# Cross attention: the first weight tile of each group is transposed by DMA, through GpSimd, instead of by TensorE

**Profile.** How to read it: one execution, slowest core, us unless ns; L and a number is a source line. 1 busy time by engine, 2 the same in 40 slices (tenths; PEclk the granted TensorE clock), 3 DMA queues, 4 the chain that set the end, 5 groups by cost and what they waited for, 6 DMA issues and landing times.

```text
span 641.5 us, 11718 instructions
## 1 busy us (share of the span) xinstructions
PE 626.4 (98%) x3870; PEld 556.2 (87%) x3870; DVE 486.6 (76%) x1059; ACT 439.2 (68%) x1129; POOL 74.2 (12%) x93
## 2 busy tenths in 40 slices
PE   8989998999999999999999999999999999999997
PEld 7778877899889998898888988889888988889886
DVE  4768877778878788777887688777887687876884
ACT  3767776757777677666777577776776677766771
POOL 5230001400022000210004000130002100040000
PEclk9999999999999999999999999999999999999999
DMA  6021255332424224162310312120120311100001
GB/s 193 23 63 28 63 134 120 92 106 64 89 66 107 75 55 113 43 159 44 68 49 17 88 39 40 42 55 31 38 63 16 86 38 38 41 4 11 14 13 43
DMA packets 53053, 39.66 MB, mean 62 GB/s; under 512 B 36294, under 2 KB 50322, under 8 KB 53010
## 3 DMA queue, kind: packets, MB, share of 16 engines
q1 hardware_dynamic: 52722, 38.12, 24.8%
q10 hardware_dynamic: 288, 0.98, 0.4%
HBM read 27.15 MB, written 11.93 MB: 61 GB/s over the span
## 4 chain that ended last, share of the span: by engine, by line
PE 85%; DVE 8%; ACT 3%; issue 2%; DMA 1%; DVEq 0%; ACTq 0%; SPq 0%
PE tbank L679 17%; PE ring L551 9%; PE pv L748 9%; PE pv L749 9%; PE pv L750 9%; PE ring L552 9%; PE ring L553 9%; PE ring L759 4%; DVE mx L902 3%; DVE wt_lo L1032 2%; PE tbank L681 2%; ACT weights L786 1%; ACT wt_hi L872 1%; PE ring L559 1%; PE ring L592 1%
## 5 line engine op out<-in xcount | busy, mean ns | idle before, releaser
L872 ACT ACTIVATE wt_hi<-tbank 128x512 fp32r<-128x512 f32 (+1 forms) x312 | 181.7, 583 | 172.6 <-PE tbank L679 115.8
L902 DVE TENSOR_REDUCE mx<-ring 128x1 f32<-128x512 f32 (+1 forms) x309 | 193.7, 652 | 89.0 <-PE ring L553 88.6
L1032 DVE TENSOR_TENSOR wt_lo<-tbank,wt_hi 128x512 fp32r<-128x512 f32 (+3 forms) x312 | 189.8, 621 | 34.2 <-ACT wt_hi L872 34.0
L786 ACT ACTIVATE weights<-ring,neg_max 128x512 f32<-128x512 f32 (+1 forms) x309 | 200.7, 660 | 0.4
L679 PEld LDWEIGHTS tbank<-ident,weights 128*128 128x128 f32 (+1 forms) x1144 | 136.1, 140 | 53.8 <-issue 16.9
L679 PE MATMUL tbank<-ident,weights 128*128 128x128 f32 (+1 forms) x1144 | 176.8, 271 | 5.8 <-DVE wt_lo L1032 4.6
L551 PE MATMUL ring<-ctxT_hi,q_hi 128*128 128x512 f32 (+2 forms) x309 | 138.1, 447 | 1.6 <-DVE xT_lo L918 1.6
L748 PE MATMUL pv<-wt_hi,ctx_hi 128*128 128x384 f32 (+1 forms) x341 | 125.9, 369 | 0.0
L552 PE MATMUL ring<-ctxT_lo,q_hi 128*128 128x512 f32 (+2 forms) x309 | 117.9, 382 | 0.0
L553 PE MATMUL ring<-ctxT_hi,q_lo 128*128 128x512 f32 (+2 forms) x309 | 117.5, 380 | 0.0
L749 PE MATMUL pv<-wt_hi,ctx_lo 128*128 128x384 f32 (+1 forms) x341 | 116.9, 343 | 0.0
(11 more groups left out here) (126 smaller groups left out, 465.2 us busy)
## 6 DMA issues: line engine op xcount, KB each, us to landing
q_hi<-q_store_hi SPq DMA_DIRECT2D x28, 200.0 KB, 3.9
q_lo<-q_store_lo SPq DMA_DIRECT2D x28, 200.0 KB, 4.2
ctx_in<-in_ctx_dram SPq DMA_DIRECT2D x7, 704.0 KB
recip_rows<-recip_line SPq DMA_DIRECT2D x24, 192.0 KB, 4.3
q_store_hi<-stage SPq DMA_DIRECT2D x16, 200.0 KB, 2.9
q_store_lo<-stage SPq DMA_DIRECT2D x16, 200.0 KB, 3.8
q_store_hi<-stage SPq DMA_DIRECT2D x16, 150.0 KB, 2.6
q_store_lo<-stage SPq DMA_DIRECT2D x16, 150.0 KB, 3.0
```

Source lines behind the costliest of these rows:

```text
L786: done = act.activation(weights[:, t % 2, START[c]:START[c] + WIDTH[c]], src[:, 0:WIDTH[c]], ACT.Exp, bias=neg_max[:, t:t + 1], accum_out= ...
L872: act.activation(wt_hi[g % 2][:, CS * c:CS * c + CS, at:at + r], tbank[k % TBANKS][:, :, 0:r], ACT.Copy).then_inc(wt_hi_done, 1)
L902: dve.tensor_reduce(mx[:, t, c:c + 1], src[:, 0:WIDTH[c]], AX.X, ALU.max).then_inc(chunk_max, 1)
L1032: done = dve.tensor_tensor(wt_lo[g % 2][:, part, at:at + r], tbank[k % TBANKS][:, 0:n, 0:r], wt_hi[g % 2][:, part, at:at + r].bitcast(F32) ...
```

**Old kernel.**

- time, median of three runs: 643.33 us
- time of the profiled execution: 643.25 us
- its span in the trace: 641.5 us
- TensorE matmuls (PE) busy: 626.4 us, 98%
- TensorE weight loads (PEld) busy: 556.2 us, 87%
- VectorE (DVE) busy: 486.6 us, 76%
- ScalarE (ACT) busy: 439.2 us, 68%
- GpSimd (POOL) busy: 74.2 us, 12%
- chain that ended last, by engine: PE 85%, DVE 8%, ACT 3%, issue 2%, DMA 1%

**Reference program.**

```
# x (8, 100, 128), ctx (8, 1444, 128), 16 heads, all float32
qh = (x @ W_qs).reshape(B, Lq, 16, 64)
kh = (ctx @ W_ks).reshape(B, 1444, 16, 64)
vh = (ctx @ W_vs).reshape(B, 1444, 16, 64)
attn = softmax(einsum('bqhd,bkhd->bhqk', qh, kh) / 8)
out = einsum('bhqk,bkhd->bqhd', attn, vh).reshape(B, Lq, 1024) @ fc_w + fc_b
return layernorm(out + x) * ln_g + ln_b
```

**Change tried.** The first tile of each group (in the first batch only of the groups that begin with tiles 3, 6 and 9) is not transposed by TensorE. GpSimd copies its weights, taken as pairs of 16-bit words, into a tile with all low words and a tile with all high words, in four parts of three slots; SyncE issues a DMA transpose of each part; GpSimd joins the words again; ScalarE copies the high half and GpSimd subtracts the low half, both from SBUF. The last 36 keys stand several times in the weights, as before; VectorE subtracts their low half. GpSimd's context halves of a batch are made between these parts. The number of product slots in each tile step is changed, and the loop over batches 4 to 6 is written out. To make room, `attended` takes the place of `A`, and the result that of `x_in`.

```diff
-PRODUCT_SLOTS = [4, 4, 4, 5, 3, 4, 4, 4, 4, 3, 3, 2, 4]
+PRODUCT_SLOTS = [6, 3, 3, 6, 3, 3, 6, 3, 3, 4, 3, 2, 3]
...
+PARTS = 4
+PS = SLOTS // PARTS
+HALVES_BUFS, TURNED_BUFS, JOINED_BUFS = 3, 2, 2
...
+    def by_dma(kind):
+        return [group.start for group in GROUPS if kind or group.start]
+
+    def by_pe(kind):
+        return [t for t in range(TILES) if t not in by_dma(kind)]
...
-        weights = sb("weights", [P, 2, P * FULL + STACK])
+        weights = sb("weights", [P, 2, P * SLOTS])
+        halves = [sb(f"halves{i}", [P, 2, PS * P], U16) for i in range(HALVES_BUFS)]
+        turned_halves = [sb(f"turned{i}", [P, 2 * PS, P], U16) for i in range(TURNED_BUFS)]
+        joined = [sb(f"joined{i}", [P, PS, P]) for i in range(JOINED_BUFS)]
...
-        def batches(eng, body):
-
-            for b in range(LOOP):
-                body(b, b)
-            with eng.Fori(LOOP, B - 1) as b:
-                body(b, LOOP)
+        def batches(body):
+
+            for b in range(B - 1):
+                body(b, min(b, LOOP))
             body(B - 1, LAST)
...
+            def turn_parts(n, first_of_all):
+
+                for p in range(PARTS):
+                    sp.wait_ge(halved, n * PARTS + (p + 1))
+                    if p >= TURNED_BUFS or not first_of_all:
+
+                        sp.wait_ge(joined_done, n * PARTS + (p + 1 - TURNED_BUFS))
+                    sp.dma_start_transpose(turned_halves[p % TURNED_BUFS][:, :, :],
+                                           halves[p % HALVES_BUFS][:, :, :].rearrange("p h k -> p (h k)"))\
+                      .then_inc(turned_done[p % TURNED_BUFS], 16)
+
             def body(b, kind):
                 for t in range(TILES):
+                    if t in by_dma(kind):
+                        turn_parts(dma_tile(b, kind, t), kind == 0 and t == by_dma(0)[0])
...
+            def halve(b, n, t, p, first_of_all):
+
+
+                last_chunk = (P * PS * (p + 1) - 1) // (CS * P)
+                pool.wait_ge(exp_done, b * NC + (CHUNKS * t + last_chunk + 1))
+                if p >= HALVES_BUFS:
+
+                    q = p - HALVES_BUFS
+                    pool.wait_ge(turned_done[q % TURNED_BUFS], n * 32 + (q // TURNED_BUFS + 1) * 16)
+                elif not first_of_all:
+                    q = max(q for q in range(PARTS) if q % HALVES_BUFS == p)
+                    pool.wait_ge(turned_done[q % TURNED_BUFS], n * 32 + ((q // TURNED_BUFS + 1) * 16 - 32))
+                words = weights[:, t % 2, P * PS * p:P * PS * (p + 1)].bitcast(U16)
+                pool.tensor_copy(halves[p % HALVES_BUFS][:, :, :], words.rearrange("p (k h) -> p h k", h=2))\
+                    .then_inc(halved, 1)
+
+            def join(n, p, first_of_all):
+
+                pool.wait_ge(turned_done[p % TURNED_BUFS], n * 32 + (p // TURNED_BUFS + 1) * 16)
+                if p >= JOINED_BUFS or not first_of_all:
+
+                    pool.wait_ge(dma_lo_done, n * PARTS + (p + 1 - JOINED_BUFS))
+                    if p == (PARTS - 1) % JOINED_BUFS:
+                        pool.wait_ge(dma_rest_done, n)
+                words = joined[p % JOINED_BUFS][:, :, :].rearrange("p s r -> p (s r)").bitcast(U16)
+                pool.tensor_copy(words.rearrange("p (k h) -> p h k", h=2),
+                                 turned_halves[p % TURNED_BUFS][:, :, :].rearrange("p (h s) r -> p h (s r)", h=2))\
+                    .then_inc(joined_done, 1)
+
+            def low_part(n, t, p):
+
+                g = group_of(t)
+                count = min(PS, FULL - PS * p)
+                slots = slice(PS * p, PS * p + count)
+                pool.wait_ge(dma_hi_done, n * PARTS + (p + 1))
+                pool.tensor_tensor(wt_lo[g % 2][:, slots, 0:P], joined[p % JOINED_BUFS][:, 0:count, :],
+                                   wt_hi[g % 2][:, slots, 0:P].bitcast(F32), ALU.subtract).then_inc(dma_lo_done, 1)
...
+                for t in by_dma(kind):
+                    n, first_of_all = dma_tile(b, kind, t), first and t == by_dma(0)[0]
+                    for p in range(PARTS):
+                        halve(b, n, t, p, first_of_all)
+                    if t == 0:
+                        context_halves(b, 0, first)
+                    join(n, 0, first_of_all)
+                    join(n, 1, first_of_all)
+                    low_part(n, t, 0)
+                    if t == 0:
+                        context_halves(b, 1, first)
+                    join(n, 2, first_of_all)
+                    low_part(n, t, 1)
+                    join(n, 3, first_of_all)
+                    low_part(n, t, 2)
+                    low_part(n, t, 3)
+                    if t == 0:
+                        context_halves(b, 2, first)
...
-                            pe.wait_ge(wt_lo_done, b * NC + CHUNKS * (GROUPS[g].start - 1) + c + 1)
+                            pe.wait_ge(wt_lo_done, turned(b, kind, turn(kind, GROUPS[g].start - 1, c) + 1 if g
+                                                          else c + 1 - CHUNKS))
+                        if kind or g > 1:
+
+                            n = dma_tile(b, kind, GROUPS[g - 1].start) if g else dma_tile(b, kind, 0) - 1
+                            if s % PS == 0:
+                                pe.wait_ge(dma_lo_done, n * PARTS + (s // PS + 1))
+                            if s == FULL:
+                                pe.wait_ge(dma_rest_done, n + 1)
                         if s == 0 and first and g == 1:
                             pe.wait_ge(*start_read_out([e for e in in_order[0] if first_bank[e] == PV_BANK][-1]))
...
-                        transpose_weights(t, c)
+                        if t not in by_dma(kind):
+                            transpose_weights(t, c)
...
+                    def high_part(p):
+
+
+                        n = dma_tile(b, kind, GROUPS[g].start)
+                        act.wait_ge(joined_done, n * PARTS + (p + 1))
+                        act.activation(wt_hi[g % 2][:, PS * p:PS * p + PS, 0:P], joined[p % JOINED_BUFS][:, :, :],
+                                       ACT.Copy).then_inc(dma_hi_done, 1)
+
...
+                        if t not in by_dma(kind):
+                            k = turn(kind, t, c)
+                            act.wait_ge(wt_ready, turned(b, kind, k + 1))
+                            act.activation(wt_hi[g % 2][:, CS * c:CS * c + CS, at:at + r],
+                                           tbank[k % TBANKS][:, :, 0:r], ACT.Copy).then_inc(wt_hi_done, 1)
                         if first and t < LATE_STEPS and c < CHUNKS - 1:
                             start(LATE[t, c])
+                    if t - 1 in by_dma(kind):
+                        high_part(0)
+                    if t - 2 in by_dma(kind):
+                        high_part(2)
...
+                            if tile - 2 in by_dma(kind) and c == 0:
+
+                                act.wait_ge(halved, dma_tile(b, kind, tile - 2) * PARTS + PARTS)
                             exp_chunk(src, bb, tile, c)
+                    if t - 1 in by_dma(kind):
+                        high_part(1)
+                    if t - 2 in by_dma(kind):
+                        high_part(3)
...
+                        if t in by_dma(kind):
+                            return
...
+                    if t - 2 in by_dma(kind):
+
+                        n = dma_tile(b, kind, t - 2)
+                        dve.wait_ge(dma_hi_done, n * PARTS + PARTS)
+                        both = wt_hi[g % 2][LOW, FULL, 0:P]
+                        dve.tensor_tensor(both, joined[(PARTS - 1) % JOINED_BUFS][LOW, PS - 1, :], both.bitcast(F32),
+                                          ALU.subtract).then_inc(dma_rest_done, 1)
```

More of the change, by code:

```diff
@@ L21 @@
 F32R = mybir.dt.float32r
+U16 = mybir.dt.uint16
 ALU = mybir.AluOpType
@@ L105, in cross_attention, with turns, turn, turned @@
     NC = CHUNKS * TILES
+    def by_dma(kind):
+        return [group.start for group in GROUPS if kind or group.start]
+    def by_pe(kind):
+        return [t for t in range(TILES) if t not in by_dma(kind)]
+    def turns(kind):
+        return CHUNKS * len(by_pe(kind))
+    def turn(kind, t, c):
+        return CHUNKS * by_pe(kind).index(t) + c
+    def turned(b, kind, n):
+        return n if kind == 0 else b * turns(1) + (turns(0) - turns(1) + n)
+    def dma_tile(b, kind, t):
+        before = by_dma(kind).index(t)
+        return before if kind == 0 else b * len(by_dma(1)) + (len(by_dma(0)) - len(by_dma(1)) + before)
     QBLOCKS = HEADS // QG
@@ L213, in cross_attention @@
         recip_rows = sb("recip_rows", [P, P * len(GROUPS[-1])])
-        attended = sb("attended", [P, ROWS])
+        merged_at = nc.sbuf_base
         A = sb("A", [P, HEADS, P])
+        attended = nc.alloc_sbuf_tensor_at("attended", [P, ROWS], F32, offset=merged_at)
         M = sb("M", [P, HEADS, P])
@@ L237, in cross_attention @@
         squared = sb("squared", [Q, P])
-        z = sb("z", [Q, B, P])
+        z = x_in
```

(103 more changed lines are left out.)

**Forecast.** The prediction took TensorE, busy nearly without a gap, to bound the kernel. From 643 us it took the 41 us saving and added 21 us of waits: 623 us, between 604 and 652, with 0.66 for faster.

**Effect.** New time over old: 1.146, so slower.

The changed kernel takes 737.65 us (four runs, 732.69 to 740.49; the traced one is the slowest) against 643.28 us: a ratio of 1.146, with a 95% interval of 1.140 to 1.153. It is 94 us slower, where 623 us was forecast.

A forecast was written before the change was run, and what follows sets the result against it.

The forecast's parts named there:

- The saving: On TensorE, moving the weight transposes of 31 of 104 tiles away takes 1.3 us each, 41 us, off the path.
- GpSimd's work: On GpSimd, copies of 1.1 us and subtractions of 1.01 make 13 us a tile, 60 a batch with context; it fits.
- The way to a slower kernel that was named: Half-word copies at 1.6 us or far dearer DMA transposes fill GpSimd, over 80 us a batch, about 660 us; slower had 0.29.
- Four transposes at about 3 us: On the DMA path, four transposes at about 3 us each, like 200 KB stores, mostly hide behind GpSimd's work.
- The waits: In a batch's first group GpSimd needs 21 us against TensorE's 16.5; charged 3 us of TensorE in each of seven batches.

**Why the prediction was wrong.**

**The main cause.** The change made the kernel 94 us slower (643.3 to 737.7 us) because steps of the new way of a tile (copies on GpSimd, transposes that SyncE issues, joins on GpSimd, the high half on ScalarE) stand, in the programs of engines that work in order, where each wait stops something TensorE needs. Two places were shown by moving them. First, on SyncE the transposes of a group came behind the reciprocals, query stores and loads of the tile before; with the first two transposes ahead of these the kernel took 710.9 us. Second, at the end of each group VectorE waited for ScalarE's last copy of joined words before it took the attended rows (the finished rows of the second product) and the maxima; with that subtraction a step later it took 716.1 us. With all four transposes first and the subtraction later it took 689.4 us, and a batch late in the run, the mean of two in the trace, 76.7 us instead of 85.2 (74.3 before the change). A kernel that leaves the transposes out, with the subtraction later, took 635.6 us and 73.0 us a late batch, with the same 51 us of work on GpSimd. So 8.5 of the 12.2 us that a late batch lost against that kernel were order. What the other 3.7 are stays open: the transposes' own time, the wait of GpSimd's fourth copy for the first transpose and late context loads all lie in them, and no run separates these.

**The saving: 31 tiles times 1.3 us, 41 us, leave TensorE's path.** Over-sized, as far as the runs show. The nearest run, without transposes and with the subtraction later, is 21 us below the kernel with the same uneven slots and all transposes on TensorE (656.9 us), though GpSimd's and ScalarE's new work is still in it. TensorE's busy time in a late batch fell by 3.6 us, from 73.7 to 70.1, where the sum had counted 4 x 1.3 = 5.3; that is 0.9 us a tile, or 28 us for 31. The uneven numbers of product slots, part of the change, were not in the sum at all; in the kernel before they cost 13 us.

**GpSimd's work: a half-word copy costs about 1.1 us, a subtraction 1.01, and this fits into a batch.** Right. The copies took 0.83 and 1.05 us and the subtraction 0.96, which makes 4 x (0.83 + 1.05 + 0.96) = 11.4 us a tile instead of 13. GpSimd was busy 56% of the span. The way to a slower kernel that was named, about 660 us by copies at 1.6 us or transposes much dearer than a store that fill GpSimd, is therefore not what happened: a late batch did take over 80 us, but with GpSimd busy for 51 of them.

**Four transposes at about 3 us, like a store of 200 KB, mostly hide behind GpSimd's work.** The size was right in the median and the hiding was not. The trace has them landing 2.9 us after issue in the median, with the stores at 2.7 to 3.6. The Trainium skill, in "Advanced Engine Details and Errata", section "X-Bar Transpose (TRN2)", says that such transposes are as fast as regular DMAs. By the median landing times the trace agrees; by the time on the DMA engines (an estimate from totals, 1.1 us against 0.8 for as many bytes before the change) it does so less. But SyncE was busy 1.24 us with issuing each, against 0.3 to 0.5 us with most of its ordinary transfers, and they went out 0 to 7.9 us after their first part was ready, some 77 us over 31 groups by the timeline. And the first transpose of a group, for which the join waits, landed after 4.6 us in the median, behind transfers that SyncE had just issued: in one group, where two loads of 200 KB had just gone out, the first part came back 4.4 us after its issue began (434.63 to 439.03), and in the run with all four transposes first, in a group with none ahead, after 2.6 us (394.86 to 397.48). The median landing was 2.5 us there. Moving the transposes ahead thus mended two things at once, the late issue and the slower landing, and no run tells their shares.

**The waits: 3 us of TensorE in each of seven batches, because ScalarE and VectorE stand still in the first group only.** This step failed. A late batch took 85.2 us where the sum allowed 74.3 - 5.3 + 3 = 72. The waits came in all groups: ScalarE waited for joins 29 times, 69.9 us in all, and VectorE 31 times for ScalarE's last copy, 40.1 us, in 31 groups. The prediction counted the work of each engine against the length of a group and put a wait only where the work didn't fit. It didn't follow one group's chain (copy, queue, transpose, join, copy on ScalarE, exponentials) through each engine's program, and SyncE's program was left out.

**A cost that was not counted: the clock.** After some of TensorE's waits its clock falls too. In the kernel after, it stood still for 2.1 us before 409.26 us, and from 410.2 us on the granted clock was 0.50, the 1.2 GHz level, for 3.2 us (window and length, busy us of TensorE's matmuls and weight loads, VectorE, ScalarE and GpSimd, then granted clock, DMA share, GB/s):

```profile
405.00:407.00 2.00, 2.00 (x10) 1.51 (x9) 0.62 (x2) 2.00 (x8) 1.97 (x2) 1.00 0.00 0
407.00:409.20 2.20, 0.17 (x1) 0.00 (x0) 1.73 (x6) 0.35 (x1) 1.78 (x3) 1.00 0.04 1
...
410.20:413.40 3.20, 3.20 (x11) 3.20 (x11) 0.76 (x3) 2.25 (x7) 3.20 (x5) 0.50 0.35 37
413.50:419.00 5.50, 5.50 (x35) 4.95 (x34) 3.58 (x7) 2.03 (x4) 2.28 (x4) 1.00 0.69 160
```

Not each wait did this: after one of 2.1 us before 581.7 us the clock stayed at 1.00. Over the whole span the mean clock fell from 0.999 to 0.962, which at 0.038 x 738.8 is at most 28 us of TensorE at full speed. It went with the waits: without transposes and with the subtraction later the mean was 0.997.

**What to carry to other kernels.**

Work that is moved to an idle engine can be paid in latency rather than in busy time, as here, where GpSimd was busy 56%: follow one item through the program of every engine that it crosses, the queue that issues its transfers included, and ask what each in-order wait holds up behind it. A transfer on the path doesn't belong behind a round trip of another one, and a small late step (here 0.29 us on VectorE) doesn't belong ahead of what the bottleneck waits for. To split such a loss, time one batch in the traces: the whole time of a run can hide a cost that the experiment itself has added elsewhere.

**What the runs showed of the hardware that was not expected.**

A DMA transpose of 128 rows of 768 half words (196,608 bytes) holds SyncE's queue for 1.24 us (median) and the DMA engines for longer than its bytes suggest. The change adds about 99,200 packets and 24.4 MB to the queue (151,922 packets and 62.51 MB after, 52,722 and 38.12 before), which is 800 packets of about 246 bytes on average for each of 124 transposes. The engines' busy time rose from 24.8% of 641.5 us to 40.3% of 738.8 us, that is by 139 us, or 1.1 us of all 16 engines for each, if the whole rise is theirs. At the rate of before, 159 us for 38.12 MB, as many bytes would take 0.8 us.

GpSimd copies 768 half words in 0.83 us where it reads every second one, and in 1.05 us where it writes to every second place: 1.1 and 1.4 ns for each, against 2.0 to 2.6 ns in its operations with two inputs (1.04 us for 512 words, 1.01 us for 384). Between these two copies, the one with the strided writes is the dearer.
